# Two beta buffers in place of three, and a new order of the late part of each pass, in a two-state delta-rule attention

## The chip, the cores and the metric

The kernel runs as one program on 1 core of one Trainium2 chip. The metric is the device time of one execution in microseconds; with several executions the median is given.

## What is computed

The program is a stack of twelve sublayers on x of 64 sequences by 32 steps by 128 features. The change is inside one of them, `l1_attn`, a linear attention with two states per head (16 heads, 64 by 64 each). The recurrence over the 32 steps of a sequence is:

```python
S0 = jnp.zeros((Bs, H, DH, DH), x.dtype)

def step(carry, inp):
    S, R = carry
    q_t, k_t, v_t, a_t, aR_t, b_t, g_t = inp
    kn = k_t / jnp.maximum(jnp.linalg.norm(k_t, axis=-1, keepdims=True), 1e-12)
    pred = jnp.einsum('bhji,bhj->bhi', S, kn)
    r = jnp.clip(v_t - pred, -CLIP, CLIP)
    S = a_t[..., None] * S
    kp = jnp.einsum('bhd,bhde->bhe', kn, S)
    S = S + b_t[..., None, None] * kn[..., None] * (v_t - kp)[..., None, :]
    o = jnp.einsum('bhji,bhj->bhi', S, q_t)
    R = aR_t[..., None] * R
    kpR = jnp.einsum('bhd,bhde->bhe', kn, R)
    R = R + g_t[..., None, None] * kn[..., None] * (r - kpR)[..., None, :]
    o = o + jnp.einsum('bhji,bhj->bhi', R, q_t)
    return ((S, R), o)
```

q, k and v are projections of the normed x; a, aR, b (beta) and g (its counterpart for R) are sigmoids of projections. The output is o times a weight matrix, plus x. All is float32.

## The kernel before

The steps of a sequence are not run one after the other. For a tile of 128 tokens (four sequences; there are 16 tiles, NT) the kernel builds, for every head, the 32 by 32 matrices that relate the steps of a sequence, in five doubling levels (`LEVELS`), inverts two triangular ones, and then applies them to the values.

A loop over i from 0 to NT + 1 stands in the program of each engine and works on several tiles at once: tile i is in the doubling (`now`), tile i + 1 gets its projections (`new`), tile i - 1 is inverted and scaled (`mid`), tile i - 2 is applied (`old`). This text calls one turn of it a pass. The order within each engine is written out by hand, each engine works in that order, and semaphores join them. There are no DMAs in the loop.

- TensorE (L3308 to L3363): `fill_s` and `fill_r` of levels 1 to 4 are 128 recorded small matmuls each (L3176); `project_q`, `project_k`, `project_ar`, `project_a` make the projections (L3113); `project_nb` makes beta's logits and the sums of squares of k (L3149 to L3152); `broadcast` spreads the inverse norms (L3164); `step_y`, `step_z`, `step_u`, `step_p`, `step_y2`, `step_z2`, `step_wr` (L3213), `step_o` (L3281, L3282) and `step_out` (L3295) apply tile i - 2. `fill_0`, in two halves and 128 matmuls together, is level 0 of tile i + 1.
- VectorE (L3558 to L3606): `advance` and `keep_s`, `keep_r` per level. `keep_s(i, 0)` (L3465, L3470) writes `ms[i % 2]`, whose earlier content, of tile i - 2, ScalarE must have read: the waits on `wideM` guard this. `norms` (L3375, L3376) clips and inverts the norms, `keys` (L3385) scales k by them, `begin` (L3398 to L3400) makes the rows that `fill_0` needs, `turn` and `turn_back` (L3528) transpose in and out of the inversion, `corner` and `clip` serve the apply steps.
- ScalarE (L3064 to L3101): `take` copies PSUM out for the next apply step (L2977). `take_nb` takes beta by a sigmoid (L3019), the norms by a square root (L3020), and the negated beta (L3022). `widen(i, j)`, two calls each (L3035), spreads small matrix j (0 to 4) into `wideM`; the counter `wideM` goes up by one for each. `widen_x` (L3045) does so from `kc` for the inverses. `columns` (L3052, L3055) copies keys.
- GpSimdE (L2958 to L2964): `gather`, the merges that invert, then `scale`, which multiplies tile i - 1's matrices by beta in pass i and ends with L2956; it counts `scaled` up once per tile.

`beta` has three buffers, taken by tile number modulo 3. The buffer that `take_nb` of tile j writes was last read by `scale` of tile j - 3.

Of the kernel before, what the change touches and what calls it, by code (L numbers as in the profile page):

```python
# [21 lines left out]
H = 16  # L22
# [2782 lines left out]
def l1_attn(k):  # L2805
# [8 lines left out]
    with ph:  # L2814
# [16 lines left out]
                    free=s["resid"])  # L2831
        small, beta = sb("small", [64, 128]), sb("beta", [128, 3, 2, 2 * H])
        a, ar = sb("a", [128, 32, T]), sb("ar", [128, 32, T])
# [30 lines left out]
        def _(pool):  # L2864
# [69 lines left out]
            def gather(i):  # L2934

                pool.wait_ge(s["mS"], i * LEVELS + LEVELS)
                pool.wait_ge(s["mR"], i * LEVELS + LEVELS)
                pool.wait_ge(s["beta"], i + 1)
                if i + 1 < NT:
                    pool.wait_ge(s["mS"], (i + 1) * LEVELS + 2)  # L2940
                if i > 0:
                    pool.wait_ge(s["wideX"], i * 2)
                at = kc[:].rearrange("p (t c) -> p c t", t=T)
                minus = beta[:, i % 3, 1].unsqueeze(2).to_broadcast([128, 2 * H, T])
                tt(at[:, :H, :], ms[:, i % 2, :, 0, :], minus[:, :H], ALU.mult)  # L2945
                tt(at[:, H:, :], mr[:, i % 2, :, 1, :], minus[:, H:], ALU.mult).then_inc(s["kc"], 1)

            def scale(i):

                plus = beta[:, i % 3, 0]  # L2950
                x = ll[:, i % 2].rearrange("p n h t -> p (n h) t")
                tt(x, x, plus.unsqueeze(2).to_broadcast([128, 2 * H, T // 2]), ALU.mult)
                x = ms[:, i % 2, :, 1:3, :].rearrange("p h f t -> p h (f t)")
                tt(x, x, plus[:, :H].unsqueeze(2).to_broadcast([128, H, 2 * T]), ALU.mult)
                x = mr[:, i % 2, :, 0, :]
                tt(x, x, plus[:, H:].unsqueeze(2).to_broadcast([128, H, T]), ALU.mult).then_inc(s["scaled"], 1)  # L2956
# [10 lines left out]
        def _(act):  # L2967
# [45 lines left out]
            def take_nb(i):  # L3013
                act.wait_ge(s["nb_mm"], i + 1)
                if i > 0:
                    act.wait_ge(s["bc_mm"], i)
                if i >= 3:
                    act.wait_ge(s["scaled"], i - 2)
                activation(beta[:, i % 3, 0], k.ps[6][:, :2 * H], ACT.Sigmoid).then_inc(s["sigm"], 1)  # L3019
                activation(small[:], k.ps[7][:64, :128], ACT.Sqrt).then_inc(s["nb"], 1)  # L3020
                act.wait_ge(s["sigm"], i + 1)
                nc.scalar.mul(beta[:, i % 3, 1], beta[:, i % 3, 0], -1.0).then_inc(s["beta"], 1)  # L3022

# [13 lines left out]

            def widen_x(i, n):
                if n == 0:
                    act.wait_ge(s["back"], i + 1)  # L3040
                if i > 0:
                    act.wait_ge(s["wr_mm" if n else "u_mm"], i * 2)
                x = kc[:].rearrange("p (t c) -> p c t", t=T)[:, n * H:(n + 1) * H, :]
                for h in range(2):
                    ins = activation(wideX[:, n * H:(n + 1) * H, 32 * h:32 * h + 32], x, ACT.Identity, scale=part[:, h:h + 1])  # L3045
                ins.then_inc(s["wideX"], 1)
# [17 lines left out]
            for i in range(NT + 2):  # L3064
                old, mid, new = 0 <= i - 2 < NT, 0 <= i - 1 < NT, i + 1 < NT
                if old and i <= NT:
                    take(i - 2, "v_mm", v, "A", "v")
                if new:
                    take_q(i + 1)
                if old:  # L3070
                    take(i - 2, "y_mm", ya, "A", "y")
                    widen_x(i - 2, 1)
                    widen(i - 2, 4)
                if new:
                    take_k(i + 1)
                if old:
                    take(i - 2, "u_mm", u, "A", "u")
                if new:
                    take_gate(i + 1, 1)
                if new:  # L3080
                    take_nb(i + 1)
                if old:
                    take(i - 2, "y2_mm", ya, "A", "y2")
                if new:
                    take_gate(i + 1, 0)
                if old:
                    take(i - 2, "wr_mm", ya, "A", "wr")
                if mid:
                    widen(i - 1, 3)
                    widen(i - 1, 0)  # L3090
                if old:
                    take(i - 2, "o_mm", rd, "B", "o")
                if mid:
                    widen(i - 1, 1)
                    widen(i - 1, 2)
                if new:
                    columns(i + 1)
                if mid:
                    widen_x(i - 1, 0)
                if i == NT:  # L3100
                    take(i - 1, "v_mm", v, "A", "v")  # L3101

        @block.tensor
        def _(pe):
# [33 lines left out]
            def project_a(i):  # L3138
                pe.wait_ge(s["q"], i * 2 + 2)
                if i > 0:  # L3140
                    pe.wait_ge(s["nb"], i + 1)
                projected(i, 2, bank_gate(i, 0), "gate_mm")

            def project_nb(i):
                pe.wait_ge(s["k"], i * 2 + 2)
                pe.wait_ge(s["q"], i * 2 + 2)
                if i >= 3:
                    pe.wait_ge(s["r"], i * 2 - 4)
                nc.tensor.matmul(k.ps[6][:, :2 * H], tokens(i), wbg[:], start=True, stop=False)  # L3149
# [5 lines left out]
            def broadcast(i):  # L3155

                pe.wait_ge(s["small"], i + 1)
                if i > 0:
                    pe.wait_ge(s["gate"], i * 4 + 4)
                if i >= 3:  # L3160
                    pe.wait_ge(s["t2"], i * 2 - 4)
                for p in range(hp):
# [66 lines left out]
            def step_y(i):  # L3229
                pe.wait_ge(s["wideX"], i * 2 + 1)  # L3230
                pe.wait_ge(s["v"], i * 2 + 2)
                apply(i, "A", inv(0), v, "y_mm")
# [21 lines left out]
            def step_y2(i):  # L3254
                pe.wait_ge(s["wideX"], i * 2 + 2)
                pe.wait_ge(s["r"], i * 2 + 2)
# [4 lines left out]
            def step_z2(i):  # L3261
                pe.wait_ge(s["wideM"], i * 5 + 5)
                pe.wait_ge(s["y2"], i * 2 + 2)
# [8 lines left out]
            def step_o(i):  # L3272
                pe.wait_ge(s["wideM"], i * 5 + 4)
                pe.wait_ge(s["wr"], i * 2 + 2)
# [33 lines left out]
            for i in range(NT + 2):  # L3308
# [23 lines left out]
                if now:  # L3332
                    fill_r(i, 2)
                if new:
                    project_nb(i + 1)
                if old:
                    step_y2(i - 2)
                if now:
                    fill_s(i, 3)
                if new:  # L3340
                    project_a(i + 1)
                if now:
                    fill_r(i, 3)
                if old:
                    step_z2(i - 2)
                if now:
                    fill_s(i, 4)
                if new:
                    broadcast(i + 1)
                if old:  # L3350
                    step_wr(i - 2)
                if now:
# [3 lines left out]
                if new:  # L3356
                    fill_0(i + 1, 0)
                    fill_0(i + 1, 1)
                if old:
                    step_out(i - 2)  # L3360
                if i == NT:
                    values(NT - 1)
                    step_y(NT - 1)  # L3363

        @block.vector
        def _(dve):
# [107 lines left out]
            def keep_s(i, lv):  # L3474

                m_, m = ms[:, i % 2], 1 << lv
                if lv == 0:
                    dve.wait_ge(s["m0_mm"], i * 2 + 2)
                    if i >= 2:
                        dve.wait_ge(s["wideM"], (i - 2) * 5 + 3)  # L3480
                        dve.wait_ge(s["kc"], i - 1)
# [7 lines left out]
                else:  # L3489
                    if i >= 2:  # L3490
                        dve.wait_ge(s["wideM"], (i - 1) * 5)
                    part_ = k.psum[:, 0:2, :384].rearrange("p n (h f t) -> p n h f t", h=hp, f=3)
# [5 lines left out]
            def keep_r(i, lv):  # L3498

                m_, m = mr[:, i % 2], 1 << lv  # L3500
                if lv == 0:
                    dve.wait_ge(s["m0_mm"], i * 2 + 2)
                    if i >= 2:
                        dve.wait_ge(s["wideM"], (i - 2) * 5 + 4)
                    keep_0(i, m_, 0, 5, 2, "mR")
# [52 lines left out]
            for i in range(NT + 2):  # L3558
# [24 lines left out]
                if now:  # L3583
                    keep_s(i, 2)
                    advance_r(i, 2)
                    keep_r(i, 2)
                if new:
                    norms(i + 1)
                if now:
                    advance_s(i, 3)  # L3590
                    keep_s(i, 3)
                    advance_r(i, 3)
                    keep_r(i, 3)
                if old:
                    corner(i - 2, "z2_mm", rd, "t2")
                if mid:
                    turn_back(i - 1)
                if now:
                    keep_s(i, 4)
                if new:  # L3600
                    keys(i + 1)
                if now:
                    keep_r(i, 4)
# [165 lines left out]
```

## Time and profile before

| what | us |
| --- | --- |
| median of 3 runs | 2978.85 |
| the runs | 2978.76, 2978.85, 2997.36 |
| profiled execution | 2997.36 |
| its span, first to last instruction | 2995.5 |
| TensorE matmuls busy | 2416.7 (81%) |
| VectorE busy | 1938.0 (65%) |
| ScalarE busy | 1362.6 (45%) |
| GpSimdE busy | 1003.7 (34%) |

The profiled execution is the slowest of the three runs; 2 us of its time lie around the span. Busy times are of the whole program, of which the changed sublayer is about a third. In the rows PE is TensorE, DVE is VectorE, ACT is ScalarE, POOL is GpSimdE. A bracket behind an instruction tells the idle time of its engine just before it and what ended it; "issue" means that nothing the profile shows did.

### The profile page before, as it was taken

Reading aid. Unit: us, or ns where it says so; the run is one execution under the profiler, and the core shown is the slowest. Engines: PE = TensorE matmul, PEld = TensorE weight load, DVE = VectorE, ACT = ScalarE, POOL = GpSimd, SP = SyncE. Lnnn points to the kernel's source line nnn. Section 1 sums busy time; section 2 is a strip of 40 time slices with the busy share of each in tenths; the row PEclk is TensorE's granted clock in tenths of the full one; section 3 lists DMA queues with packets and bytes.
Section 4 is the critical chain, followed back from the end, with each engine's and each line's share of the span. In section 5 each row is a group of like instructions: output and inputs, shape, how many; then the busy total and the mean of one; then the engine's idle time right before and its main releaser. Section 6 shows DMA issues by size and latency. Waiting matters only on the chain. (4 is left out here: it accounts for less than half of the span.)

```text
span 2995.5 us, 115635 instructions
## 1 busy us (share of the span) xinstructions
PE 2416.7 (81%) x49947; PEld 1874.3 (63%) x49947; DVE 1938.0 (65%) x4625; ACT 1362.6 (45%) x3252; POOL 1003.7 (34%) x1250
## 2 busy tenths in 40 slices
PE   8978478999976688778788787669998997798754
PEld 6745465655555577677777676548876564576643
DVE  3448335777756887788778787157777666554752
ACT  5443133444444344554445443457776553563420
POOL 0000324556650455344533455311112440370014
PEclk9979677999997799999989998979999998896866
DMA  3200331111110000000000000012221003242014
GB/s 101 63 1 29 113 117 53 47 47 46 47 58 3 3 4 4 4 4 4 4 4 4 4 4 4 3 28 61 64 61 58 4 4 107 73 101 65 5 44 120
DMA packets 80270, 117.47 MB, mean 39 GB/s; under 512 B 11490, under 2 KB 66034, under 8 KB 79234
## 3 DMA queue, kind: packets, MB, share of 16 engines
q1 hardware_dynamic: 71250, 100.31, 10.8%
q0 software_dynamic: 8576, 10.53, 1.6%
q8 instruction: 365, 5.98, 0.8%
q14 instruction: 79, 0.65, 0.1%
HBM read 98.16 MB, written 16.51 MB: 38 GB/s over the span
## 5 line engine op out<-in xcount | busy, mean ns | idle before, releaser
L2469 POOL TENSOR_SCALAR l1xs_p<-l1xs_p,l1xs_col 128x257 f32<-128x257 f32 x256 | 234.3, 936 | 204.4 <-DVE l1xs_col L2425 204.4
L3176 PE MATMUL psum<-l1d_rw,l1d_cols 64*32 64x48 f32 x16384 | 190.0, 210 | 118.2 <-issue 89.7
L3176 PEld LDWEIGHTS psum<-l1d_rw,l1d_cols 64*32 64x32 f32 x16384 | 165.3, 108 | 138.7 <-issue 129.4
L2390 ACT ACTIVATE l1xs_p<-psum,l1xs_col 128x257 f32<-128x257 f32 x256 | 119.7, 473 | 209.7 <-DVE l1xs_col L2420 203.6
L2945 POOL TENSOR_TENSOR l1d_kc<-l1d_ms,l1d_beta 128x512 f32<-128x512 f32 x16 | 17.4, 1088 | 493.8 <-DVE l1d_ms L3487 476.7
L2432 DVE STREAM_TRANSPOSE l1xs_pt<-l1xs_p 128x288 f32<-128x288 f32 x256 | 122.4, 478 | 79.1 <-POOL l1xs_p L2469 79.0
L3432 DVE TENSOR_TENSOR l1d_rw<-l1d_rw,l1d_tots 128x1536 f32<-128x1536 f32 (+1 forms) x96 | 137.4, 1431 | 43.1 <-PE psum L3176 42.3
L3113 PE MATMUL psum<-XN,l1d_wp 128*128 128x128 f32 x1024 | 146.2, 300 | 10.9 <-issue 8.8
L3113 PEld LDWEIGHTS psum<-XN,l1d_wp 128*128 128x128 f32 x1024 | 133.6, 210 | 24.2 <-issue 21.1
L2354 PE MATMUL psum<-l1xs_pt,l1xs_vals 32*128 32x512 f32 x1152 | 136.6, 604 | 0.0
L2342 PE MATMUL psum<-l1xs_keys,l1xs_qx 128*32 128x257 f32 x2048 | 133.1, 392 | 3.7 <-DVE l1xs_qx L2414 1.9
L2977 ACT COPY l1d_ya<-psum 128x512 f32<-128x512 f32 x96 | 54.7, 583 | 176.6 <-PE psum L3213 176.6
L2634 PE MATMUL psum<-consts,l2x_p 128*86 128x128 f32 x768 | 118.5, 277 | 0.8 <-ACT l2x_pt L2693 0.5
L1986 POOL TENSOR_TENSOR l2a_phi<-l2a_pos,l2a_ex 128x512 f32<-128x512 f32 x64 | 80.0, 1271 | 116.3 <-ACT l2a_ex L1972 116.3
L2719 ACT ACTIVATE l2x_p<-psum,l2x_top 128x257 f32<-128x257 f32 x256 | 117.9, 475 | 0.2 <-DVE l2x_top L2757 0.2
L2580 POOL TENSOR_TENSOR l2x_lane<-l2x_rec,l2x_pick 128x128 f32<-128x128 f32 x64 | 25.7, 401 | 234.8 <-DVE l2x_rec L2764 130.0
L2420 DVE TENSOR_REDUCE l1xs_col<-psum 128x1 f32<-128x257 f32 x256 | 100.9, 408 | 2.8 <-PE psum L2342 2.6
L2693 DVE COPY l2x_pt<-psum 86x384 f32<-86x384 f32 x128 | 70.8, 553 | 46.5 <-PE psum L2634 36.9
L3213 PE MATMUL psum<-l1d_ya,l1d_wideM 64*64 64x64 f32 x2048 | 75.5, 232 | 26.4 <-ACT l1d_a L3007 12.0
L2323 PEld LDWEIGHTS psum<-XN,l1x_wqk 128*128 128x128 f32 x512 | 66.6, 203 | 46.9 <-issue 32.6
L2342 PEld LDWEIGHTS psum<-l1xs_keys,l1xs_qx 128*32 128x32 f32 x2048 | 61.6, 111 | 54.2 <-issue 25.1
L2354 PEld LDWEIGHTS psum<-l1xs_pt,l1xs_vals 32*128 32x128 f32 x1152 | 54.5, 184 | 62.7 <-issue 62.6
(563 smaller groups left out, 6863.1 us busy)
## 6 DMA issues: line engine op xcount, KB each, us to landing
l2f_w<-in_l2f_w SPq DMA_DIRECT2D x16, 768.0 KB
l1xs_vals<-in_ctx_strips SPq DMA_DIRECT2D x16, 576.0 KB
l0f_w<-in_l0f_w SPq DMA_DIRECT2D x15, 579.0 KB
l0x_ctxT<-in_ctxT SPq DMA_DIRECT2D x16, 516.0 KB, 3.7
l1xs_keys<-in_ctxT SPq DMA_DIRECT2D x16, 516.0 KB
l2x_ctxK<-in_ctxT SPq DMA_DIRECT2D x64, 129.0 KB, 2.1
l2x_ctxV<-in_ctxT SPq DMA_DIRECT2D x64, 129.0 KB, 2.1
l3f_w<-in_l3f_w SPq DMA_DIRECT2D x15, 193.5 KB
```

What stands on the lines that cost most here:

```text
L1986: nc.gpsimd.tensor_tensor(phi[:, g % 2, j, :], pos[:, g % 2, j, :], ex[:, g % 2, j, :], ALU.add).then_inc(s["phi"], 1)
L2342: mm = nc.tensor.matmul(score_ps(t)[32 * c:32 * c + 32, :S2], qx[:, g % 2, n, 32 * c:32 * c + 32], keys[:, g % 2, c, :S2], start=True, sto ...
L2354: mm = nc.tensor.matmul(u_ps[c][:], vals[r, g % 2, j, :], pt[r, g % 2, :, j, :], start=(j == 0), stop=(j == STRIP - 1))
L2390: nc.scalar.activation(p[:, t % 4, :S2], score_ps(t)[:, :S2], ACT.Exp, bias=col[:, 0, t % 4:t % 4 + 1], accum_out=col[:, 1, t % 4:t % 4 + ...
L2420: nc.vector.tensor_reduce(col[:, 0, t % 4:t % 4 + 1], score_ps(t)[:, :S2], AX.X, ALU.max, negate=True).then_inc(s["mx"], 1)
L2432: nc.vector.transpose(pt[:, g % 2, n].rearrange("p j r -> p (j r)"), p[:, t % 4, :]).then_inc(s["pt"], 1)
L2469: nc.gpsimd.tensor_scalar(p[:, t % 4, :S2], p[:, t % 4, :S2], col[:, 2, t % 4:t % 4 + 1], None, ALU.mult).then_inc(s["norm"], 1)
L2634: mm = nc.tensor.transpose(t_ps[j % 2][:KC, c * 128:(c + 1) * 128], p[:, l, j, c * KC:(c + 1) * KC], k.const("ident"))
L2719: nc.scalar.activation(p[:, l % 2, j, :S2], s_ps[j][:, :S2], ACT.Exp, bias=top[:, l % 2, j:j + 1], accum_out=sums[:, l % 2, j:j + 1]).then ...
L3113: mm = nc.tensor.matmul(k.ps[into + j][:, e * 128:(e + 1) * 128], wp[:, n, c:c + 128], tokens(i), start=True, stop=True)
L3176: mm = nc.tensor.matmul(k.ps[bank0 + pr + e // per * 2][b * T:b * T + T, e % per * w:(e % per + 1) * w], columns[rr, at:at + T], moving[rr ...
L3432: tt(x, x, over, ALU.mult)
```

## The change

- `beta` has two buffers (modulo 2). `take_nb(j)` waits from tile 2 on for `scaled` of at least j - 1, where it waited from tile 3 on for j - 2.
- `widen_x`, which did the two halves of `kc` in two places (two calls each, L3099 and L3072), does all of it at once in two calls of double width, after the copies of o. `gather` counts accordingly, and `step_y` waits for all of it.
- ScalarE's order: `take_nb` comes after the second gate; widenings 3 and 0 ahead of the copies of wr, widening 4 behind them (it was in the next pass), then o, `widen_x`, widenings 1 and 2, `columns`. In pass NT the copies of v come before the widenings.
- `keep_s(i, 0)` waits for all five widenings of tile i - 2 in place of the first three; the later waits of `keep_r(i, 0)` and `keep_s(i, 4)` on widenings fall away.
- TensorE's order: `project_a` ahead of `fill_s(3)`, `step_z2` ahead of `fill_r(3)`, `project_nb` from before `step_y2` to after `fill_r(3)`, `broadcast` behind `step_wr`, `step_out` between the halves of `fill_0`. Its waits move with them.
- VectorE's order: `corner` of z2 ahead of `keep_s(3)`, `norms` behind `keep_r(3)`, `turn_back` behind `keys`.

```diff
--- before.py
+++ after.py
@@ -2829,7 +2829,7 @@
         first = Norm(k, ph, affine, base=4)
...
                     free=s["resid"])
-        small, beta = sb("small", [64, 128]), sb("beta", [128, 3, 2, 2 * H])
+        small, beta = sb("small", [64, 128]), sb("beta", [128, 2, 2, 2 * H])
         a, ar = sb("a", [128, 32, T]), sb("ar", [128, 32, T])
...
         ksq = sb("ksq", [128, hp, 128])
@@ -2939,15 +2939,15 @@
                 if i + 1 < NT:
...
                 if i > 0:
-                    pool.wait_ge(s["wideX"], i * 2)
+                    pool.wait_ge(s["wideX"], i)
                 at = kc[:].rearrange("p (t c) -> p c t", t=T)
-                minus = beta[:, i % 3, 1].unsqueeze(2).to_broadcast([128, 2 * H, T])
+                minus = beta[:, i % 2, 1].unsqueeze(2).to_broadcast([128, 2 * H, T])
                 tt(at[:, :H, :], ms[:, i % 2, :, 0, :], minus[:, :H], ALU.mult)
...
-                plus = beta[:, i % 3, 0]
+                plus = beta[:, i % 2, 0]
                 x = ll[:, i % 2].rearrange("p n h t -> p (n h) t")
...
                 x = ms[:, i % 2, :, 1:3, :].rearrange("p h f t -> p h (f t)")
@@ -3014,12 +3014,12 @@
                 act.wait_ge(s["nb_mm"], i + 1)
...
                     act.wait_ge(s["bc_mm"], i)
-                if i >= 3:
-                    act.wait_ge(s["scaled"], i - 2)
-                activation(beta[:, i % 3, 0], k.ps[6][:, :2 * H], ACT.Sigmoid).then_inc(s["sigm"], 1)
+                if i >= 2:
+                    act.wait_ge(s["scaled"], i - 1)
+                activation(beta[:, i % 2, 0], k.ps[6][:, :2 * H], ACT.Sigmoid).then_inc(s["sigm"], 1)
                 activation(small[:], k.ps[7][:64, :128], ACT.Sqrt).then_inc(s["nb"], 1)
                 act.wait_ge(s["sigm"], i + 1)
-                nc.scalar.mul(beta[:, i % 3, 1], beta[:, i % 3, 0], -1.0).then_inc(s["beta"], 1)
+                nc.scalar.mul(beta[:, i % 2, 1], beta[:, i % 2, 0], -1.0).then_inc(s["beta"], 1)
...
@@ -3035,14 +3035,13 @@
                     ins = activation(y, x, ACT.Identity, scale=part[:, sign + h:sign + h + 1])
...
-            def widen_x(i, n):
-                if n == 0:
-                    act.wait_ge(s["back"], i + 1)
+            def widen_x(i):
+                act.wait_ge(s["back"], i + 1)
                 if i > 0:
-                    act.wait_ge(s["wr_mm" if n else "u_mm"], i * 2)
-                x = kc[:].rearrange("p (t c) -> p c t", t=T)[:, n * H:(n + 1) * H, :]
+                    act.wait_ge(s["wr_mm"], i * 2)
                 for h in range(2):
-                    ins = activation(wideX[:, n * H:(n + 1) * H, 32 * h:32 * h + 32], x, ACT.Identity, scale=part[:, h:h + 1])
+                    ins = activation(wideX[:, :, 32 * h:32 * h + 32], kc[:].rearrange("p (t c) -> p c t", t=T), ACT.Identity,
+                                     scale=part[:, h:h + 1])
                 ins.then_inc(s["wideX"], 1)
...
             def columns(i):
@@ -3069,36 +3068,38 @@
                     take_q(i + 1)
...
                     take(i - 2, "y_mm", ya, "A", "y")
-                    widen_x(i - 2, 1)
-                    widen(i - 2, 4)
                 if new:
...
                     take_gate(i + 1, 1)
-                if new:
-                    take_nb(i + 1)
                 if old:
...
                     take_gate(i + 1, 0)
-                if old:
-                    take(i - 2, "wr_mm", ya, "A", "wr")
-                if mid:
+                    take_nb(i + 1)
+                if mid and i != NT:
                     widen(i - 1, 3)
...
                 if old:
+                    take(i - 2, "wr_mm", ya, "A", "wr")
+                if mid and i != NT:
+                    widen(i - 1, 4)
+                if old:
                     take(i - 2, "o_mm", rd, "B", "o")
+                if mid:
+                    widen_x(i - 1)
+                if i == NT:
+                    take(i - 1, "v_mm", v, "A", "v")
+                    widen(i - 1, 3)
+                    widen(i - 1, 0)
+                    widen(i - 1, 4)
                 if mid:
...
                     columns(i + 1)
-                if mid:
-                    widen_x(i - 1, 0)
-                if i == NT:
-                    take(i - 1, "v_mm", v, "A", "v")
...
         def _(pe):
@@ -3137,15 +3138,17 @@
...
                 pe.wait_ge(s["q"], i * 2 + 2)
-                if i > 0:
-                    pe.wait_ge(s["nb"], i + 1)
-                projected(i, 2, bank_gate(i, 0), "gate_mm")
-
-            def project_nb(i):
-                pe.wait_ge(s["k"], i * 2 + 2)
-                pe.wait_ge(s["q"], i * 2 + 2)
                 if i >= 3:
                     pe.wait_ge(s["r"], i * 2 - 4)
+                projected(i, 2, bank_gate(i, 0), "gate_mm")
+
+            def project_nb(i):
+                if i == 0:
+                    pe.wait_ge(s["k"], 2)
+                else:
+                    pe.wait_ge(s["gate"], i * 4 + 4)
+                if i >= 3:
+                    pe.wait_ge(s["t2"], i * 2 - 4)
                 nc.tensor.matmul(k.ps[6][:, :2 * H], tokens(i), wbg[:], start=True, stop=False)
...
                 for p in range(hp):
@@ -3155,10 +3158,6 @@
             def broadcast(i):
...
                 pe.wait_ge(s["small"], i + 1)
-                if i > 0:
-                    pe.wait_ge(s["gate"], i * 4 + 4)
-                if i >= 3:
-                    pe.wait_ge(s["t2"], i * 2 - 4)
                 for p in range(hp):
...
                     mm = nc.tensor.matmul(k.ps[6 + p % 2][:, p // 2 * 128:(p // 2 + 1) * 128], hsel[r, p // 2, :],
@@ -3227,7 +3226,7 @@
                                      ).then_inc(s["v_mm"], 1)
...
             def step_y(i):
-                pe.wait_ge(s["wideX"], i * 2 + 1)
+                pe.wait_ge(s["wideX"], i + 1)
                 pe.wait_ge(s["v"], i * 2 + 2)
...
@@ -3252,14 +3251,13 @@
                 apply(i, "B", wide(0), u, "p_mm")
...
             def step_y2(i):
-                pe.wait_ge(s["wideX"], i * 2 + 2)
                 pe.wait_ge(s["r"], i * 2 + 2)
...
             def step_z2(i):
-                pe.wait_ge(s["wideM"], i * 5 + 5)
+                pe.wait_ge(s["wideM"], i * 5 + 3)
                 pe.wait_ge(s["y2"], i * 2 + 2)
...
                     pe.wait_ge(s["gate"], i * 4 + 16)
@@ -3270,7 +3268,7 @@
                 apply(i, "A", inv(1), ya, "wr_mm")
...
             def step_o(i):
-                pe.wait_ge(s["wideM"], i * 5 + 4)
+                pe.wait_ge(s["wideM"], i * 5 + 5)
                 pe.wait_ge(s["wr"], i * 2 + 2)
...
                     pe.wait_ge(s["kn"], i * 2 + 8)
@@ -3331,33 +3329,34 @@
                     step_p(i - 2)
...
                     fill_r(i, 2)
-                if new:
-                    project_nb(i + 1)
                 if old:
                     step_y2(i - 2)
-                if now:
-                    fill_s(i, 3)
                 if new:
...
                 if now:
-                    fill_r(i, 3)
+                    fill_s(i, 3)
                 if old:
...
                 if now:
+                    fill_r(i, 3)
+                if new:
+                    project_nb(i + 1)
+                if now:
                     fill_s(i, 4)
+                if old:
+                    step_wr(i - 2)
                 if new:
                     broadcast(i + 1)
-                if old:
-                    step_wr(i - 2)
                 if now:
...
                     fill_0(i + 1, 0)
-                    fill_0(i + 1, 1)
                 if old:
                     step_out(i - 2)
+                if new:
+                    fill_0(i + 1, 1)
                 if i == NT:
...
                     step_y(NT - 1)
@@ -3477,7 +3476,7 @@
                 if lv == 0:
...
                     if i >= 2:
-                        dve.wait_ge(s["wideM"], (i - 2) * 5 + 3)
+                        dve.wait_ge(s["wideM"], (i - 1) * 5)
                         dve.wait_ge(s["kc"], i - 1)
...
                     return
@@ -3487,8 +3486,6 @@
                         ins = vc.copy_predicated(cut(m_[:, pairs_[pr]], m), mask(lv, 3),
...
                 else:
-                    if i >= 2:
-                        dve.wait_ge(s["wideM"], (i - 1) * 5)
                     part_ = k.psum[:, 0:2, :384].rearrange("p n (h f t) -> p n h f t", h=hp, f=3)
...
                     vc.copy_predicated(two(m_[:, :, 1, 16:]), top, part_[:, :, :, 1, :])
@@ -3500,8 +3497,6 @@
                 m_, m = mr[:, i % 2], 1 << lv
...
                     dve.wait_ge(s["m0_mm"], i * 2 + 2)
-                    if i >= 2:
-                        dve.wait_ge(s["wideM"], (i - 2) * 5 + 4)
                     keep_0(i, m_, 0, 5, 2, "mR")
...
                 dve.wait_ge(s["mR_mm"], i * (LEVELS - 1) + lv)
@@ -3584,21 +3579,21 @@
                     keep_s(i, 2)
...
                     keep_r(i, 2)
-                if new:
-                    norms(i + 1)
+                    advance_s(i, 3)
+                if old:
+                    corner(i - 2, "z2_mm", rd, "t2")
                 if now:
-                    advance_s(i, 3)
                     keep_s(i, 3)
...
                     keep_r(i, 3)
-                if old:
-                    corner(i - 2, "z2_mm", rd, "t2")
-                if mid:
-                    turn_back(i - 1)
+                if new:
+                    norms(i + 1)
                 if now:
...
                     keys(i + 1)
+                if mid:
+                    turn_back(i - 1)
                 if now:
...
                 if new:
```

## Rows read from the trace of the kernel before

**Rows 1.** the page: its first line.
```profile
span 2995.5 us, 115635 instructions
```

**Rows 2.** timeline of TensorE, starts of passes 2, 7, 8, 15: start, length.
```profile
1037.41 1.38 PE L3176 MATMUL psum<-l1d_rw,l1d_cols 64*32 64x48 f32 x128 [2.23 <-DVE l1d_tots L3437]
...
1336.23 1.38 PE L3176 MATMUL psum<-l1d_rw,l1d_cols 64*32 64x48 f32 x128 [1.18 <-DVE l1d_tots L3437]
...
1400.36 1.38 PE L3176 MATMUL psum<-l1d_rw,l1d_cols 64*32 64x48 f32 x128 [1.19 <-DVE l1d_tots L3437]
...
1831.65 1.38 PE L3176 MATMUL psum<-l1d_rw,l1d_cols 64*32 64x48 f32 x128 [1.10 <-DVE l1d_tots L3437]
```

**Rows 3.** busy time in a stretch: length; PE, PEld, DVE, ACT, POOL; clock.
```profile
1037.40:1831.60 794.20, 635.82 (x24008) 573.13 (x24008) 632.02 (x1028) 376.28 (x737) 363.53 (x507) 0.94 0.02 4
```

**Rows 4.** list of waits, 1037 to 1832: us, times, longest.
```profile
PE psum L3176 <- issue: 84.7, 66, 2.6
ACT l1d_beta L3019 <- PE psum L3152: 80.9, 13, 8.3
...
PE psum L3213 <- ACT l1d_a L3007: 12.0, 11, 1.7
```

**Rows 5.** timeline of GpSimdE, last multiply of scale, passes 1, 2, 7.
```profile
1020.49 1.04 POOL L2956 TENSOR_TENSOR l1d_mr<-l1d_mr,l1d_beta 128x512 f32<-128x512 f32 x1
...
1076.37 1.06 POOL L2956 TENSOR_TENSOR l1d_mr<-l1d_mr,l1d_beta 128x512 f32<-128x512 f32 x1
...
1374.84 1.23 POOL L2956 TENSOR_TENSOR l1d_mr<-l1d_mr,l1d_beta 128x512 f32<-128x512 f32 x1
```

**Rows 6.** timeline of TensorE, late in passes 7 and 8.
```profile
1372.64 2.08 PE L3213 MATMUL psum<-l1d_ya,l1d_wideM 64*64 64x64 f32 x64 [0.87 <-ACT l1d_a L3007]
...
1382.50 1.29 PE L3176 MATMUL psum<-l1d_rw,l1d_cols 64*32 64x32 f32 x128
...
1386.37 0.27 PE L3282 MATMUL psum<-l1d_wideM,l1d_ya 64*64 64x64 f32 x1 [1.56 <-issue]
...
1435.57 1.16 PE L3164 MATMUL psum<-l1d_small,l1d_hsel 32*128 32x128 f32 x16
...
1438.77 1.16 PE L3176 MATMUL psum<-l1d_rw,l1d_cols 64*32 64x32 f32 x112
...
1445.58 0.46 PE L3282 MATMUL psum<-l1d_wideM,l1d_ya 64*64 64x64 f32 x8
```

**Rows 7.** timeline of ScalarE, pass 7: beta, then o and widening 1.
```profile
1363.86 0.20 ACT L3019 ACTIVATE l1d_beta<-psum 128x32 f32<-128x32 f32 x1 [7.13 <-PE psum L3152]
1364.07 1.28 ACT L3020 ACT_TABLE_LOAD   x1
...
1387.84 1.07 ACT L2977 COPY l1d_rd<-psum 128x512 f32<-128x512 f32 x2 [2.60 <-PE psum L3282]
1388.80 1.34 ACT L3035 ACTIVATE l1d_wideM<-l1d_ms,l1d_part 128x512 f32<-128x512 f32 x2
```

**Rows 8.** timeline of VectorE, pass 7: norms, turn_back, keys, next keep_s(0).
```profile
1365.67 0.94 DVE L3375 TENSOR_SCALAR l1d_small<-l1d_small 64x128 f32<-64x128 f32 x1 [0.39 <-ACT l1d_small L3020]
1366.64 0.94 DVE L3376 RECIPROCAL l1d_small<-l1d_small 64x128 f32<-64x128 f32 x1
...
1376.94 1.23 DVE L3528 STREAM_TRANSPOSE l1d_kc<-l1d_xi 128x1024 f32<-128x1024 f32 x1
...
1379.70 1.29 DVE L3385 TENSOR_TENSOR l1d_rw<-psum,l1d_cols 128x512 f32<-128x512 f32 x2 [0.56 <-PE psum L3164]
...
1391.61 1.32 DVE L3465 COPY_PREDICATED l1d_ms<-l1d_imask,psum 128x128 f32<-128x128 int32 x4 [1.87 <-PE psum L3176]
```

**Rows 9.** ScalarE by line and shape, passes 2 to 14; mean ns.
```profile
L3045 ACT ACTIVATE l1d_wideX<-l1d_kc,l1d_part 128x512 f32<-128x512 f32 x52 | 61.8, 1238 | 0.0
...
L3035 ACT ACTIVATE l1d_wideM<-l1d_ms,l1d_part 128x512 f32<-128x512 f32 x52 | 34.6, 718 | 0.0
...
L3035 ACT ACTIVATE l1d_wideM<-l1d_ll,l1d_part 128x256 f32<-128x256 f32 x52 | 23.6, 506 | 1.7 <-POOL l1d_mr L2956 1.7
```

More of the change, by code:

```diff
@@ L3139, in project_a @@
                 pe.wait_ge(s["q"], i * 2 + 2)
-                if i > 0:
-                    pe.wait_ge(s["nb"], i + 1)
+                if i >= 3:
+                    pe.wait_ge(s["r"], i * 2 - 4)
                 projected(i, 2, bank_gate(i, 0), "gate_mm")
             def project_nb(i):
-                pe.wait_ge(s["k"], i * 2 + 2)
-                pe.wait_ge(s["q"], i * 2 + 2)
+                if i == 0:
+                    pe.wait_ge(s["k"], 2)
+                else:
+                    pe.wait_ge(s["gate"], i * 4 + 4)
                 if i >= 3:
-                    pe.wait_ge(s["r"], i * 2 - 4)
+                    pe.wait_ge(s["t2"], i * 2 - 4)
                 nc.tensor.matmul(k.ps[6][:, :2 * H], tokens(i), wbg[:], start=True, stop=False)
```

## The prediction

> **What bounds the kernel now.** All edits lie in one stage, `l1_attn`, so the first view to read is the page: it gives the span of the profiled execution [rows 1]. The timeline of TensorE shows the beat of the stage. Loop pass i begins, for this text, where TensorE starts `fill_s(i, 1)`; pass 2 begins at 1037.41 and pass 15 at 1831.65 [rows 2], so 13 passes take 794.2 us, 61.1 each. The reader should see that no engine is full over that stretch: TensorE 635.8 busy, VectorE 632.0, ScalarE 376.3, GpSimdE 363.5 of 794.2 [rows 3]. So the order and the waits set the time, not one engine's work.
>
> The list of waits tells which ones end last now [rows 4]. TensorE stands 84.7 us in `fill` with nothing to wait for but its own issue; a visible semaphore wait of it in the part that is edited is 12.0 us for the gate copy. ScalarE waits 80.9 us for `project_nb`, which costs nothing: it has time. It is time that matters below, though, because ScalarE's order is what changes most.
>
> The last view is the timeline of pass 7 on each engine (1336.23 to 1400.36, 64.1 us, a long one, but its steps are as everywhere). GpSimdE's `scale` of the tile before ends at 1374.84 + 1.23 = 1376.07, which is 39.8 us into the pass; in pass 2 it is 1077.43 - 1037.41 = 40.0 [rows 5]. This time is fixed by the chain gather, `turn`, merges, scale, which starts early in the pass and which no edit touches. I use 40.0.
>
> **The change, part by part.** Three edits tighten a wait, the rest reorder.
>
> *Two beta buffers in place of three.* `take_nb(j)` waited for `scaled` of j - 2, now for j - 1. In pass i it is called with j = i + 1. The counter goes up once per tile, so before it asked for the scale of tile i - 2, done a pass ago; now it asks for that of tile i - 1, which ends in this same pass at 40.0. Would `project_nb` be later anyhow? In the new order it stands behind `step_y2`, `project_a`, `fill_s(3)`, `step_z2` and `fill_r(3)`. In the old order that same set with `project_nb` was done when `step_z2` ended, 1372.64 + 2.08, which is 38.5 [rows 6]. So the scale ends last, by 1.5 us, and by more in shorter passes. Queued behind the waiting `take_nb` on ScalarE are both widenings 3 and 0, the copies of wr, widening 4, the copies of o, the whole of `widen_x`, widenings 1 and 2 and `columns`. Behind its result stand `norms` on VectorE, then `broadcast` on TensorE, with `fill_r(4)`, `step_o`, both `fill_0` and `step_out` queued behind that.
>
> *The widenings and `keep_s(i, 0)`.* It waited for three widenings of the tile two back, now for all five. The fifth is widening 2, and ScalarE now does the undivided `widen_x` ahead of it (half of it came in the next pass before, the other half after `columns`). So the next pass cannot start its VectorE work until ScalarE is through.
>
> *The sum for one pass*, in us from its start:
> - 40.0: scale done.
> - Sigmoid, table load, square root: sigmoid starts at 1363.86, `norms` at 1365.67, 1.8 [rows 7, 8]. 41.8.
> - `norms`: 1365.67 to 1366.64 + 0.94, 1.9 [rows 8]. 43.7.
> - `broadcast`: 1.16 undisturbed [rows 6]. TensorE has then stood for some 5 us and may run at its lower clock, where this would be near double, so 1.6 (ends 1.2 and 2.4). 45.3.
> - `fill_r(4)` and `step_o`: from 1382.50 to the copy of o at 1387.84, 5.3, in pass 7; 1438.77 to 1446.04, 7.3, in pass 8 [rows 6, 7]. The difference is issue stalls. I take 6.0, nearer to pass 7, where TensorE had stood shortly before as it will now. 51.3. The copies of wr lie beside this: widenings 3 and 0 are about 2.3 long [rows 9], so they cost nothing unless the fill is faster than 3.6.
> - Copies of o: 1.1 [rows 7]. 52.4.
> - `widen_x`: never run undivided. Four calls of 512 columns are 4 x 1.24 = 5.0. Calls of 256 and 512 columns in `widen` take 0.51 and 0.72, so about 0.3 of a call is fixed; two calls saved give 4.4 [rows 9]. Value 4.5. 56.9.
> - Widenings 1 and 2: 1.34 each, a little overlapped, 2.5 [rows 7]. 59.4.
> - `keep_s(0)` to `fill_s(1)` of the next pass, all VectorE, back to back: 1391.61 to 1400.36, 8.7 [rows 8, 2]. 68.1.
>
> That is 7.0 more than 61.1, and 13 passes (2 to 14) give +91. Pass 1 has no old tile, so no `step_o`: from the end of scale at 1020.49 + 1.04 = 1021.53 [rows 5] come 1.8, 1.9, 1.6, then `keys` 1.3 and `turn_back` 1.2 [rows 8], `widen_x` 4.5, widenings 2.5 and 8.7: 23.5, where before `fill_s` began at 1037.41, 15.9 later. That is +7.6. Pass 0 waits for neither and stays.
>
> *What the reordering saves.* The sigmoid table load leaves the path to `step_z2` (the 12.0 us of gate waits); `project_nb` no longer stands in front of `step_y2`; `turn_back` no longer holds up `keep_s(4)` and `keys`; `step_out` fills the time in which VectorE prepares the second `fill_0`. All this lies ahead of 43.7, where TensorE now waits for `broadcast`, or beside ScalarE's run from 51.3 to 59.4. Saved there it is worth nothing. If that cover were gone, it would be up to 1 us a pass.
>
> *The end.* In the last two passes ScalarE puts `widen_x` (4.5) and five widenings (ten calls of 0.5 to 0.7) ahead of the copies of the last tile's y, while the last gather can start a little earlier since it no longer waits for a `widen_x` half in the next pass. I take +2, with -3 and +5 as ends.
>
> Total 91 + 8 + 2 = +101. The profiled execution took 2997.36, the span 2995.5 [rows 1], so it would become 3098. The median of the three runs is 2978.85, 18.5 less; the difference in the change should be the same, since the chain is of fixed pieces: 3080.
>
> A rule weighed: TensorE's "issue" stalls are real here, 84.7 us in 66 pieces [rows 4], and one of 1.56 stands inside `step_o` [rows 6]. The Trainium skill (Runtime: NRT & Kernel Launch, Instruction fetch mechanics) has the sequencer fetch its next 16 KiB block while it runs the current one and calls the cost of a boundary mostly hidden. This trace has stalls where the page would have none, if fetching is what they are. By the page the fill and `step_o` would take 5.3 - 1.56 = 3.8 in place of 6.0, a pass 65.9, and the sum +72.
>
> **Rivals.**
> 1. *Only the beta wait binds.* The widenings end before the second `fill_0` and VectorE's path sets the pass: 45.3, then from `keys` at 1379.70 to 1391.61 is 11.9 less 1.87 idle, 10.0 [rows 8], then 8.7: 64.0. For it: it needs only that ScalarE's pieces come out 4 us shorter. Against: they are rows. +2.9 x 13 + 8 + 2 = +48, 3027.
> 2. *No issue stall in `fill_r(4)` and `step_o`.* 13 x 4.8 + 8 + 2 = +72, 3051, as worked out above. Against it stand the stalls of both passes shown.
> 3. *Faster.* `project_nb` is late enough, or the merges on GpSimdE quick enough, that the scale is done first; ScalarE is then early, the table load and the `norms` order pay. Price up to -2 us a pass, about -26, 2953. It decides at 38.5 against 40.0, and needs ScalarE to finish 8 us sooner as well, which I see no row for.
> 4. *The order doesn't matter*, as issue stalls already pace TensorE at 61.1 a pass: no change, 2979. A wait of 4 to 5 us standing clear of them speaks against it.
>
> **How the numbers follow.** Forecast 0.80, rival 1 0.07, rival 2 0.06, rival 3 0.03, rival 4 0.04. The predicted time is the forecast's, 3080. Its lowest terms (1.2, 4.7 for fill and `step_o`, 4.4) give a pass of 66.3, +68 + 7 - 3 = +72; its highest (2.4, 7.3, 5.0) 70.7, +125 + 8 + 5 = +138. With some of rival 2 below and not all highest terms at once, the range is 3042 to 3112. About 1% (30 us) is what a measurement of this kernel can tell from no change. Rivals 3 and 4 and a weak form of 1 lie under it: faster 0.02, same 0.08, slower 0.90.
>
> **What would show it.** Right: in the list of waits ScalarE's sigmoid of beta (the line of `take_nb`) waits for GpSimdE's last `scale` multiply, in about 14 passes and some 5 us each; TensorE's `broadcast` follows its idle time of 4 to 6 us, released by `norms`; VectorE's first COPY_PREDICATED of a pass waits for ScalarE's widening of `mr`; the pass is near 68. Wrong: passes of 64 with that last wait absent mean rival 1; a sigmoid that still waits for TensorE's `project_nb` means rival 3 or 4. The size is wrong if `widen_x` undivided is far from 4.5 or `fill_r(4)` with `step_o` from 6.0.

## The result, and the profile after

The changed kernel takes 3077.76 us (median of 4, 3072.84 to 3081.70), the kernel before beside it 2988.11 (median of 4): a ratio of 1.029, 95% interval 1.024 to 1.035. Slower by 3%, as forecast. (The 2988.11 is the median of the three runs behind the 2978.85 given ahead and a fourth one of 3003.85.)

The first line of the page of the changed kernel, then its timeline of TensorE at the start of passes 7, 8 and 15, then its busy times from pass 2 to 15 (the answers to [rows 1] to [rows 3]):

```profile
span 3070.6 us, 115528 instructions
```

```profile
1384.39 1.40 PE L3175 MATMUL psum<-l1d_rw,l1d_cols 64*32 64x48 f32 x128
...
1449.94 1.28 PE L3175 MATMUL psum<-l1d_rw,l1d_cols 64*32 64x48 f32 x116
...
1916.07 1.70 PE L3175 MATMUL psum<-l1d_rw,l1d_cols 64*32 64x48 f32 x124 [2.09 <-DVE l1d_tots L3436]
```

```profile
1047.20:1916.10 868.90, 668.82 (x24013) 603.96 (x24015) 633.18 (x1028) 371.87 (x711) 363.23 (x507) 0.88 0.02 4
```

Thirteen passes took 794.2 us and take 868.9: 66.8 each in place of 61.1. All 13 lie between 65.5 and 68.3, where they lay between 58.3 and 64.3. That is +74.7. The whole changed sublayer takes 82 us more, with 7.5 of them in pass 1; the span grew by 75.1 only, because the rest of the program, which the change does not touch, was 7 us shorter in this trace. VectorE, ScalarE and GpSimdE are as busy as before within 5 us; TensorE has 33 us more, at a mean granted clock of 0.88 in place of 0.94. So the time went into waits, and on TensorE in part into a lower clock.

From the list of waits of the changed kernel over the same passes (in all, times, longest):

```profile
POOL l1d_kc L2945 <- DVE l1d_ms L3486: 438.7, 13, 35.3
ACT l1d_beta L3019 <- POOL l1d_mr L2956: 170.3, 13, 15.3
DVE l1d_small L3374 <- ACT l1d_small L3020: 80.5, 13, 7.6
...
DVE l1d_ms L3464 <- issue: 61.9, 13, 5.6
```

```profile
PE psum L3114 <- DVE X L3543: 50.8, 12, 5.0
PE psum L3163 <- DVE l1d_small L3375: 31.7, 12, 6.2
```

The first row is GpSimdE, which waits in each pass for VectorE's `keep_s` before it can gather. The second is the beta wait. The sigmoid waited 80.9 us for `project_nb` [rows 4]; now it waits 170.3, 13 times, for the last multiply of GpSimdE's scale. `norms` waits behind it on VectorE and `broadcast` on TensorE. The fourth row is the wait for the widenings. It stands under "issue": the profile names no one. Who it is can be read from ScalarE's and VectorE's timelines of pass 7, which ran from 1384.39:

```profile
1423.81 0.20 ACT L3019 ACTIVATE l1d_beta<-psum 128x32 f32<-128x32 f32 x1 [11.44 <-POOL l1d_mr L2956]
1424.02 1.28 ACT L3020 ACT_TABLE_LOAD   x1
...
1433.20 1.07 ACT L2977 COPY l1d_rd<-psum 128x512 f32<-128x512 f32 x2 [3.71 <-PE psum L3280]
1434.15 4.25 ACT L3043 ACTIVATE l1d_wideX<-l1d_kc,l1d_part 128x1024 f32<-128x1024 f32 x2
...
1439.53 1.32 ACT L3035 ACTIVATE l1d_wideM<-l1d_mr,l1d_part 128x512 f32<-128x512 f32 x2
```

```profile
1425.62 0.22 DVE L3374 TENSOR_SCALAR l1d_small<-l1d_small 64x128 f32<-64x128 f32 x1 [5.03 <-ACT l1d_small L3020]
1425.87 0.94 DVE L3375 RECIPROCAL l1d_small<-l1d_small 64x128 f32<-64x128 f32 x1
...
1440.94 1.30 DVE L3464 COPY_PREDICATED l1d_ms<-l1d_imask,psum 128x128 f32<-128x128 int32 x4 [4.46 <-issue]
```

ScalarE's last widening ends at 1439.53 + 1.32 = 1440.85, and VectorE's `keep_s(0)` starts at 1440.94, having idled 4.46 us. Its input from `fill_0` was there before that, as the next rows show. TensorE's and GpSimdE's timelines of the same stretch:

```profile
1426.87 1.16 PE L3163 MATMUL psum<-l1d_small,l1d_hsel 32*128 32x128 f32 x16 [0.33 <-DVE l1d_small L3375]
...
1437.64 1.09 PE L3175 MATMUL psum<-l1d_rw 64*32 64x112 f32 x64
...
1444.40 3.22 PE L3114 MATMUL psum<-XN,l1d_wp 128*128 128x128 f32 x16 [3.75 <-DVE X L3543]
1447.55 2.46 PE L3212 MATMUL psum<-l1d_v,l1d_wideX 64*64 64x64 f32 x64
```

```profile
1422.65 1.04 POOL L2956 TENSOR_TENSOR l1d_mr<-l1d_mr,l1d_beta 128x512 f32<-128x512 f32 x1
```

The second `fill_0` was done at 1438.73, 2.2 us before `keep_s(0)`. The scale ended at 1423.69 and the sigmoid began at 1423.81. Then comes something the prediction did not have: `project_q` waits 3.75 us for VectorE's `result` (L3543), which stands behind `keep_s(0)`. It also runs slower then: its 16 matmuls take 3.22 us at a mean granted clock of 0.59, where the same call took 2.02 at 1.00 in pass 7 of the kernel before.

### The profile page after: what moved, and what is told of

It reads as the page before. It is cut to its first block and busy times, and to the rows that moved or that the text cites. A ratio compares the mean times of both kernels' runs of the same rounds, so it can differ in the third digit from the quotient of the medians.

```text
span 3070.6 us, 115528 instructions
## 1 busy us (share of the span) xinstructions
PE 2438.8 (79%) x49925; PEld 1900.0 (62%) x49947; DVE 1938.9 (63%) x4625; ACT 1354.9 (44%) x3218; POOL 1003.0 (33%) x1250
## 3 DMA queue, kind: packets, MB, share of 16 engines
q1 hardware_dynamic: 71250, 100.31, 10.5%
## 5 line engine op out<-in xcount | busy, mean ns | idle before, releaser
L3114 PE MATMUL psum<-XN,l1d_wp 128*128 128x128 f32 x1024 | 164.3, 326 | 56.4 <-DVE X L3543 50.8
L3114 PEld LDWEIGHTS psum<-XN,l1d_wp 128*128 128x128 f32 x1024 | 150.8, 233 | 72.2 <-issue 68.8
L1986 POOL TENSOR_TENSOR l2a_phi<-l2a_pos,l2a_ex 128x512 f32<-128x512 f32 x64 | 80.0, 1270 | 116.5 <-ACT l2a_ex L1972 116.5
L3212 PE MATMUL psum<-l1d_ya,l1d_wideX 64*64 64x64 f32 x2048 | 77.3, 234 | 19.8 <-issue 13.4
```

Of the source, the lines that this page charges most:

```text
L1986: nc.gpsimd.tensor_tensor(phi[:, g % 2, j, :], pos[:, g % 2, j, :], ex[:, g % 2, j, :], ALU.add).then_inc(s["phi"], 1)
L3114: mm = nc.tensor.matmul(k.ps[into + j][:, e * 128:(e + 1) * 128], wp[:, n, c:c + 128], tokens(i), start=True, stop=True)
```

## The experiments

Three theories were set against each other. A: two waits in series, beta's and the widenings', set the pass. B: the beta wait alone does. C: no wait, but the new order on TensorE and its lower clock.

**Three beta buffers again.**

```diff
-        small, beta = sb("small", [64, 128]), sb("beta", [128, 2, 2, 2 * H])
+        small, beta = sb("small", [64, 128]), sb("beta", [128, 3, 2, 2 * H])
...
-                if i >= 2:
-                    act.wait_ge(s["scaled"], i - 1)
+                if i >= 3:
+                    act.wait_ge(s["scaled"], i - 2)
```

> The changed kernel with three beta buffers again and its old wait; all orders stay. Theory A (two waits in series: beta, then the five widenings behind the undivided widen_x): the sigmoid follows project_nb at about 36 us of the pass in place of 39.4; but ScalarE's widening 3 still waits for the scale at 39.3, so the copies of wr end near 42.5, step_o near 46.5 in place of 49.6, and the rest of the pass (17.2 us from there) stays: a pass of 63.7 to 64.5, about 3040. Theory B (the beta wait alone): back to passes of 61, about 2988. Theory C (the new order on TensorE and its lower mean clock, not a wait): unchanged, 3078.

Measured: 3042.89 us, ratio to before 1.022 (1.018 to 1.026), beside 2978.28 for the kernel before (the same 2978.28 holds for the next two runs and the one with `result` first). The pass is 64.15 (834.0 / 13). The list of waits of this kernel shows the sigmoid back at `project_nb`, and `keep_s(0)` idle as before:

```profile
ACT l1d_beta L3019 <- PE psum L3155: 118.7, 13, 11.1
```

```profile
DVE l1d_ms L3464 <- issue: 67.4, 13, 6.2
```

So the beta wait is worth 35 us (13 x 2.7 in the passes), and it is not all: B falls.

**Widenings 1 and 2 ahead of the undivided `widen_x`.**

```diff
+                if mid and i != NT:
+                    widen(i - 1, 1)
+                    widen(i - 1, 2)
                 if mid:
                     widen_x(i - 1)
                 if i == NT:
                     take(i - 1, "v_mm", v, "A", "v")
                     widen(i - 1, 3)
                     widen(i - 1, 0)
                     widen(i - 1, 4)
-                if mid:
                     widen(i - 1, 1)
                     widen(i - 1, 2)
```

> The changed kernel with widenings 1 and 2 ahead of widen_x on ScalarE (passes before NT), so that keep_s(0) waits for less; two beta buffers stay. Theory A: widening 2 ends at 53.1 us of the pass, before the second fill_0 ends at 54.6, so keep_s(0) starts at 54.7 in place of 57.3; the 9.5 us from there stay: a pass of 64.2 in place of 66.8, about 3044. Theory B: no change, 3078, as this wait would not bind. Theory C: no change, 3078.

Measured: 3042.50 us, ratio 1.021 (1.018 to 1.025), pass 64.15. The second wait is worth another 35 us. B and C expected nothing here. A had the time right by luck: `keep_s(0)` starts at 55.4, directly behind the end of the second `fill_0`, and not at 54.7, and from there to the next pass are 8.7 us, not the 9.5 that were to stay.

**Both.** The two diffs together.

> The changed kernel with both edits: three beta buffers, and widenings 1 and 2 ahead of widen_x. The order on TensorE and VectorE is the changed one. Theory A: step_o ends near 46.5, the second fill_0 near 51.5, and 9.5 us follow: a pass of 61, about 2995, the same as the kernel before within 1%. Theory B: 2988. Theory C: near 3078, since the order is what costs.

Measured: 3007.36 us, ratio 1.010 (1.007 to 1.013). 35 and 35 us add up: 3077.76 - 3007.36 = 70.4. They are in series, and C, as the main cause, falls: with the new order kept, 70 us are back. `keep_s(0)` is now released by TensorE:

```profile
DVE l1d_ms L3466 <- PE psum L3177: 39.2, 13, 4.4
```

But 29 us are left over the kernel before, and the time is 12 more than the 2995 expected. The busy times from pass 2 to 15 of this kernel:

```profile
1036.50:1836.30 799.80, 633.05 (x24008) 567.98 (x24008) 639.55 (x1028) 370.25 (x711) 364.07 (x507) 0.95 0.02 4
```

A pass is 61.5, and the mean granted clock is back at 0.95. So the lower clock of the changed kernel came with the two waits and not with the new order. A part of what each wait costs is paid through the clock, as with `project_q` above; how large a part was not measured apart.

**`step_out` behind both halves of `fill_0`,** on top of the two.

```diff
+                if new:
+                    fill_0(i + 1, 1)
                 if old:
                     step_out(i - 2)
-                if new:
-                    fill_0(i + 1, 1)
```

> The changed kernel with three beta buffers, widenings 1 and 2 ahead of widen_x (both as in the run that undid both waits), and step_out behind the second half of fill_0 again. From the end of step_o to the end of the second fill_0 are 5.0 us with step_out between, 3.6 in the kernel before. If step_out's place costs what is left: a pass of 60.3 to 60.8 in place of 61.5, about 2995. If issue stalls fill its place: no change, 3007.

Measured: 2996.82 us (10 executions), ratio 1.004 (1.002 to 1.006), to a median of 2986.38 of the kernel before beside it. From 1.010 to 1.004: the place of `step_out`, which the prediction took for a gain, costs something, 17 us by the ratios and 10.5 by the medians (3007.36 - 2996.82). The size is loose, as the two intervals almost meet. The one trace confirms the step but not the sum: from the end of `step_o` to the end of the second `fill_0` are 4.0 us in place of 5.0, but `step_o` itself ends 0.6 later in this trace, and the pass is 61.4, hardly below the 61.5 of the run before it. What is left, 0.4%, was not split further. The stretch after the start of pass 15 is about 120 us with these edits, against 117.3 and 115.2 in two traces of the kernel before, which would be 3 to 5 us of it.

**`result` ahead of `keep_s(0)`** in the changed kernel, for the wait of `project_q`.

```diff
-                if now:
-                    keep_s(i, 0)
                 if i >= 3:
                     result(i - 3)
+                if now:
+                    keep_s(i, 0)
```

> The changed kernel with result(i - 3) ahead of keep_s(i, 0) on VectorE, so that project_q, which waits for it, starts about 6 us sooner. A third link behind the two waits (VectorE's result, project_q, step_y, fill_s(1)): from the start of keep_s(0) to the next pass 8.5 us in place of 9.5, a pass of 65.8, about 3064. If those 9.5 us come from TensorE's lower clock or from ScalarE's late copies of v: no change, 3078.

Measured: 3075.10 us, ratio 1.032 (1.028 to 1.035), where the changed kernel has 1.029. No gain; the expectation missed. TensorE's waits in this kernel:

```profile
PE psum L3175 <- DVE l1d_tots L3436: 39.3, 13, 3.6
...
PE psum L3212 <- ACT l1d_v L2977: 26.5, 13, 3.1
```

The wait of `project_q` is gone, and TensorE waits 3 us a pass for VectorE later, at `fill_s(1)`, instead. From `keep_s(0)` to the next pass are 8.5 us now, as expected, but from the start of the pass to the end of the scale are 40.1 in place of 39.3: the saved time comes back there. From the start of `keep_s(0)` to the end of the next scale are 48.8 us in the changed kernel and 48.6 here. The closed chain of waits that sets the pass seems to run through VectorE, from `keep_s(0)` through its `advance` steps to gather, the longest row of the list of waits above, and not through `project_q`. Why TensorE's late `fill_s(1)` does no harm is our reading of the order and was not varied: VectorE has two more `advance` steps to do before it needs it.

**One more instruction on GpSimdE,** 1.96 us in this kernel's timeline, ahead of scale; in the changed kernel and, for the rival that GpSimdE sets the pass anyway, in the kernel before.

```diff
                 merge_last(i)
+                pool.wait_ge(s["inverse"], 2 * i + 2)
+                tt(tmp[:], tmp[:], tmp[:], ALU.add)
                 scale(i)
```

> The changed kernel with one more multiply-sized instruction on GpSimdE ahead of scale in each tile (an addition of 128 x 1024 on a scratch tile that nothing reads afterwards; 1.9 to 2.0 us by the like instruction of scale). Theory A: the scale ends 2.0 us later and all that follows it too, so each of the 14 passes that wait for it grows by 2.0: 28 us, about 3105. If not GpSimdE's scale but TensorE's issue or VectorE sets the pass: nothing is seen, 3078.

> The kernel before with the same instruction more on GpSimdE. Theory A: here only the widenings 3 and 0 and what follows on ScalarE wait for the scale, ahead of copies of o that come at 47.7 us of the pass: unchanged within 5 us, about 2985. If GpSimdE set the pass before as well: 28 us more.

Measured: the changed kernel 3104.49 us, ratio 1.040 (1.035 to 1.046); the kernel before with it 2987.01, ratio 1.0025 (0.9996 to 1.005), beside 2981.42. The same 1.96 us per tile cost 27 us in the one and at most some 16 in the other, likeliest 6. In the changed kernel the row of the wait grows from 170.3 to

```profile
ACT l1d_beta L3021 <- POOL l1d_mr L2956: 197.1, 13, 17.5
```

and the pass from 66.8 to 68.7. GpSimdE, 42% busy in these passes of the changed kernel, is there on the path that sets the time; in the kernel before it is not, or hardly.

**Only the two beta buffers,** in the kernel before.

```diff
-        small, beta = sb("small", [64, 128]), sb("beta", [128, 3, 2, 2 * H])
+        small, beta = sb("small", [64, 128]), sb("beta", [128, 2, 2, 2 * H])
...
-                if i >= 3:
-                    act.wait_ge(s["scaled"], i - 2)
+                if i >= 2:
+                    act.wait_ge(s["scaled"], i - 1)
```

> The kernel before with only the two beta buffers and the tighter wait of take_nb; every order is the old one. Theory A: take_nb, at about 24 us of the pass, now waits for the scale at 40, and project_a, the copies of y2, the second gate and norms stand behind it. From the end of its square root 35.3 us followed to the end of the pass; 42 and 35.3, less about 1 of cover, is a pass of 76, about 3190. If the wait had slack, or its place in the order made no difference: the 2.7 us a pass that it costs in the changed kernel, about 3015.

Measured: 3164.13 us, ratio 1.060 (1.056 to 1.063); the pass is 73.4 where 76 and some 3190 us were expected. The direction and the place are as expected, the size was too large. The waits of this kernel:

```profile
ACT l1d_beta L3019 <- POOL l1d_mr L2956: 271.8, 13, 22.4
DVE l1d_small L3375 <- ACT l1d_small L3020: 206.5, 13, 17.6
...
PE psum L3113 <- ACT l1d_small L3020: 172.2, 13, 14.9
```

Here the smaller buffer costs 178 us, in the new order 35. The last row is `project_a`, which in the old order waits for the square root of `take_nb`. So the reordering is what makes two buffers bearable: it moves the wait, with what hangs on it, later. That is what the orders are worth, and the prediction did not say it.

**The kernel before once more,** for a second trace.

> The kernel before once more, for a second trace of it: the profiled execution of before was at 2997, and its other executions are near 2978. If the 18 us between them lie in the passes of the changed sublayer, its pass is here nearer to 60 than to 61.1; if they lie elsewhere, it is 61.1 again.

Measured: 2982.53 us, ratio 0.9995 (0.9975 to 1.0016), span 2974.1.

```profile
1035.20:1819.10 783.90, 627.35 (x24008) 565.20 (x24009) 637.29 (x1028) 376.28 (x736) 359.53 (x507) 0.95 0.02 4
```

Its pass is 60.3, against 61.1 in the first trace: 10.3 of the 21.4 us between the two spans lie in these 13 passes.

## Why the prediction was right

The forecast was 3080 and 3078 came. The mechanism held, both waits at the places given. That the two times agree within 2 us is luck: the forecast added 101 us to a median of 2978.85, and the measured differences are +90 between the medians of four runs and +82 between the two traces in the changed sublayer (1069.3 to 1151.6 us).

- *The beta wait ends last.* Held. It was taken for 38.5 against 40.0 and is clearer: `project_nb` is done at 35.6 on the mean of passes 2 to 14, the scale at 39.3.
- *The widenings hold up `keep_s(0)`.* Held, at the place and in the order given.
- *The signs to look for.* Three of them missed. The profile lists the wait of `keep_s(0)` as issue, not as ScalarE's. The sigmoid waits 13.1 us a time (170.3 / 13), not some 5; with three buffers it still waits 9.1 for `project_nb` (118.7 / 13), so the two-buffer wait itself adds 4.0. And TensorE idles 2.6 us ahead of `broadcast` on the mean (31.7 / 12), not 4 to 6.
- *Norms, 1.9.* Mis-sized: 1.2 (0.22 and 0.94 with a small gap), see below.
- *`broadcast`, 1.6.* 1.55 from its start at 42.5 to its end at 44.0, on the mean. That it would take near double at the lower clock held: 2.08 in pass 3 at a granted clock of 0.50, 1.16 in pass 7 at 1.00.
- *`fill_r(4)` and `step_o`, 6.0.* 5.6, from 44.0 to 49.6. The price without a stall, 3.8, which rival 2 gave, was not reached; in pass 7 an issue stall of 1.06 stands inside `step_o` again. That instruction fetching makes these stalls no run here shows.
- *`widen_x`, 4.5.* 4.2: two calls of 2184 ns, a little overlapped.
- *`keep_s(0)` to the next pass, 8.7, all VectorE.* This step failed as put: 9.5, because TensorE was late, by its wait for `result` (4.2 us on the mean) and by its lower clock behind it, and not VectorE. `result` to `project_q` to `step_y` was overlooked; a queue behind the waiting instruction had not been followed to its end. It cost next to nothing, as the run with `result` first showed (a pass of 66.6 in place of 66.8): the scale ends at 39.3, earlier than the 40.0 of the sum by about as much.
- *The pass, 68.1.* 66.8, so 13 x 1.3 = 17 us too much. The base of 61.1 came from one trace; the second one has 60.3. Against that the passes grew by 6.5, against the first by 5.7, where 7.0 was forecast.
- *Pass 1, +7.6.* 63.1 in place of 55.6: +7.5.
- *The end, +2.* 116.5 us after the start of pass 15, 117.3 before: -0.8, inside the ends given.
- *What the reordering saves is worth nothing.* Not borne out in full. With both waits undone the new order is slower than the old by 1.0%, and the place of `step_out` is some part of that, 0.6% by the ratios. It was listed as filling free time. From the end of `step_o` to the end of the second `fill_0` are 5.0 us with it between, where they were 3.6: it delays the half that VectorE waits for.
- *Rivals.* 1 (beta alone) fell with the first two experiments: each wait gave back 35 us. 2 (no stall) fell with the measured 5.6. 3 (faster) and 4 (the order doesn't matter) fell with the result.

## What to carry to other kernels

A buffer fewer is a wait on a younger step: count by how many passes, and read from the timeline when in the pass that step ends. Then follow everything queued behind the waiting instruction, engine by engine, until it meets the next pass; two waits that lie one behind the other on that path added up here, and each undone alone gave only its own part back. And an instruction moved into a gap is free only if nobody waits for the instruction behind it.

## What the runs showed of the hardware

VectorE's first instruction of `norms`, 64 x 128 from SBUF to SBUF, takes 218 to 220 ns in all 13 passes of the changed kernel, where GpSimdE has just finished its scale and stands still (for 32.7 us in pass 7). In the kernel before, with GpSimdE in its merges, the same instruction took 434 to 1586. The instructions on the tile `l1d_small`, with shortest, median and longest duration in ns, in the kernel before, and in the changed one:

```profile
L3375 DVE TENSOR_SCALAR l1d_small<-l1d_small x13: 434/859/1586, 1062.2 to 1793.9; 64x128 f32<-64x128 f32 x13
L3376 DVE RECIPROCAL l1d_small<-l1d_small x13: 944/945/946, 1063.6 to 1795.1; 64x128 f32<-64x128 f32 x13
```

```profile
L3374 DVE TENSOR_SCALAR l1d_small<-l1d_small x13: 218/219/220, 1088.4 to 1891.2; 64x128 f32<-64x128 f32 x13
L3375 DVE RECIPROCAL l1d_small<-l1d_small x13: 944/945/945, 1088.7 to 1891.5; 64x128 f32<-64x128 f32 x13
```

The reciprocal beside it does not change. The Trainium skill (SBUF — State Buffer, SBUF: two separate sides) has VectorE and GpSimdE share one pair of SBUF ports, locked by the one instruction while the other blocks, for some of VectorE's instructions only. The traces agree with both halves of that. The run with three beta buffers shows it within one kernel: in the two of its 13 passes in which `norms` began after the scale's end, the first instruction took 0.22 us, in the other eleven 0.29 to 1.82. No run varied GpSimdE's work alone. This difference is the 0.7 by which the term of 1.9 us was too long: in the row it came from, the first instruction took 0.94 us, beside an engine that would be idle at that point.
